# Four-layer graph network on one core: the last layer as all gathers, then all scatters, with the constant-row adds moved into it

## The chip, the cores and the metric

The kernel runs on one core of one Trainium2 chip. The metric is the device time of one execution in microseconds (us); of the kernel before, three runs took 3002.42, 3002.6 and 3011.61 us, so the median is 3002.6 us. The engines are named as the profile names them: PE (TensorE), DVE (VectorE), ACT (ScalarE), POOL (GpSimd), SP (SyncE, which here only issues DMAs and waits).

## The reference, cut to what matters

There are N = 100000 nodes with rows of 128 float32 values and E = 25000 edges, sorted by `dst`. Each of four layers reads `h = relu(layernorm(x))` and adds a graph layer's result to `x`. The last one is

```
def _L3_gnn_ref(x, src, dst, edge_weights, W1, b1, W2, b2):
    deg = jnp.maximum(segment_sum(ones, src), 1.0)
    coef = jax.lax.rsqrt(deg[src] * deg[dst]) * edge_weights
    agg = segment_sum(x[src] * coef[:, None], dst)
    h = jax.nn.relu(agg @ W1 + b1)
    return h @ W2 + b2
...
x = x + _L3_gnn_ref(h, ...)
```

A node that no edge reaches has `agg = 0`, so what the last layer adds to it is one constant row, `relu(b1) @ W2 + b2`. Nodes that an edge reaches ("end rows", at most 25000) need their own sum. The third layer is similar in that a node without an edge needs only its own row, so the kernel can finish those nodes early.

## The kernel before, in words

**Data.** Edges are worked in chunks of 512 (`ROW`, four groups `G` of 128 edges), 49 chunks in all (`CHUNKS`). Rows that an edge reaches are kept apart, one row per edge, behind the N rows of the tables `state` (input of layer 2) and `state3` (input of layer 3). Layers are numbered 0 to 3 in the code.

**Dense part.** A pass over all 100000 rows (`dense2_...`) computes layers 2 and 3 for nodes without an edge, as far as their own row allows, and stores the row of after layer 2 to `state3` and to `out`. What is missing in `out` for those nodes is the constant row of the last layer.

**The constant row.** `add_constant` (L799 to L808) adds it. The constant row stands 16 times side by side in `wide`, and one call is one DMA issued by POOL with an accumulate: 128 partitions of 16 rows, 1 MB, added to `out` in memory. 49 such DMAs (`WIDE_BLOCKS`) cover `out`. The first 16 (`EARLY_ADDS`) are issued in one go before layer 2, the other 33 inside layer 2. They also fall on the rows of nodes with an edge; those are overwritten by the last layer, which for this reason must scatter after all adds have landed (`constant_added`).

**Layer 2 on end rows.** POOL gathers the source rows of a chunk with four indirect DMAs (`gather_of`, L1180 to L1190) into one of four slots of `rows_ab`; a gather of chunk c waits until ACT has read the slot of chunk c - 4 (`taken`). In step n of `run_steps` POOL issues the gather of chunk n and then, if n - 4 is 16 or more, the add number n - 4. So adds 16 to 48 follow the gathers from chunk 20 on; the last four of them come after the last gather. SP loads the destination rows and the mask of each chunk and stores the chunk's result rows to `state3`. DVE does statistics, a scan (the segment sum), products and the final add, PE turns and multiplies, ACT normalises and copies. When the last result row has landed, SP raises `ends3_stored`.

**Layer 3 on end rows.** POOL waits for `ends3_stored` and for all adds, and then runs 57 steps: in step n the gather of chunk n (four indirect DMAs from `state3`) and the scatter of chunk n - 8 (four indirect DMAs from `rows_o` into `out`, L1347). SP loads a mask (128 KB) and the chunk's own rows (256 KB) per chunk. On DVE a chunk passes `stats`, `inverse`, `shift`, `weigh`, `sums` and, five steps after its statistics, `add` (L1375 to L1380), which adds the second product and the own rows into one of the four slots of `rows_o`, after the scatter of chunk c - 4 has landed (`l3_out`). ACT does the root, the relu and the hidden relu, PE the turn and two products. ACT's relu of chunk c needs DVE's `shift` of chunk c, which DVE does behind the statistics of chunk c + 1.

`hidden` is an on-chip array of 49 x 512 values per partition, one slice per chunk. Layers 0 and 1 use it; layers 2 and 3 of the kernel before do not.

The order of the work is written out by hand: each engine has its own list of stages with a lag in steps, and semaphores are the only link between engines.

Of the kernel before, what the change touches and what calls it, by code (L numbers as in the profile page):

```python
# [8 lines left out]
ALU = mybir.AluOpType  # L9
ACT = mybir.ActivationFunctionType  # L10

P = 128
G = 4
ROW = G * P
XW = P + 2
# [7 lines left out]
def run_steps(count, stages, slow_count=0):  # L23

    steps = max([count + s[0] for s in stages if len(s) == 2] + [2 * (slow_count + s[1]) + s[0] for s in stages if len(s) == 3])
    for n in range(steps):
        for *at, lag, stage in stages:  # L30
            if not at and 0 <= n - lag < count:
                stage(n - lag)
            if at and n % 2 == at[0] and 0 <= n // 2 - lag < slow_count:
                stage(n // 2 - lag)


def build_gnn(nc, x, src, dst, edge_weight, wself_t, wneigh_t, bias0, e1_src_t, e1_dst_t, e1_b, e1_g, e1_be,
# [3 lines left out]
    CHUNKS = -(-E // ROW)  # L41
# [10 lines left out]
    def dram(name, shape, dt=F32):  # L52
        return nc.dram_tensor(name, shape, dt, kind="Internal").ap()

    state = dram("state", (N + TILES * P, XW))
    state3 = dram("state3", (N + TILES * P, P))
# [17 lines left out]
    with ExitStack() as ctx:  # L74
        def sb(name, shape, dt=F32):
            return ctx.enter_context(nc.sbuf_tensor(name, shape, dt))
# [7 lines left out]
        banks = [ctx.enter_context(nc.psum_tensor(f"bank{i}", [P, ROW], F32)) for i in range(8)]  # L84
# [12 lines left out]
        hidden = sb("hidden", [P, max(CHUNKS * ROW, 26 * ROW + 2 * TILES * 4 + G * XW + P)])  # L97
# [64 lines left out]
        rows_o = sb("rows_o", [P, 4, G, XW])  # L162
# [44 lines left out]
        def wait(eng, count, value):  # L207

            eng.wait_ge(count.sem, count.base + value)
# [133 lines left out]
        def slice_of(ap, t, width):  # L343
            return ap[:, t * width:(t + 1) * width]
# [67 lines left out]
        def rows4(ap):  # L412
            return ap.rearrange("p (g d) -> p g d", g=G)

        x1_slots = [xin[:, i * ROW:(i + 1) * ROW] for i in range(4)] + [xin[:, 4 * ROW + i * G * XW:][:, 0:ROW] for i in range(4)]
# [132 lines left out]
        def index_of(table, t, g):  # L548

            at = t * G + g  # L550
            return bass.IndirectOffsetOnAxis(ap=table[:, at:at + 1], axis=0)

        def scan(v, t, op, mask_ring, bank, dest, scanned, read_by):

            mask_ring.wait(v, t)
            if t >= 2:
                wait(v, read_by, t - 1)
            if t >= 1:
                wait(v, scanned, t)
                begin = dest[:, 1 - t % 2, ROW - 1:ROW]  # L560
            else:
                begin = 0.0
            v.tensor_tensor_scan(dest[:, t % 2, :], mask[:, t % 4, :], bank, begin, ALU.mult, op).then_inc(scanned.sem, 1)
# [101 lines left out]
        EARLY_MAPS, EARLY_ADDS = 8, 16  # L665
# [131 lines left out]
        WIDE_BLOCKS = -(-N // (4 * ROW))  # L797
        assert N % (4 * G) == 0 and WIDE_BLOCKS <= CHUNKS

        def add_constant(pool, c):  # L800

            if c == 0:
                pool.wait_ge(wide_made, 1)
                for s in range(4):
                    pool.wait_ge(dense_out[s], 48 * len(range(s, BLOCKS, 4)))
            n = min(P, N // (4 * G) - c * P)
            if c < WIDE_BLOCKS:
                pool.dma_start(out_wide[c * P:c * P + n, :], wide[0:n, :], accum_op=ALU.add).then_inc(constant_added, 16)  # L808
# [352 lines left out]
        l2_in, l2_spilt, l2_back = Ring(gathered_a, 64, 1), Ring(rows_spilt, 16, 1), dense_in[0:8]  # L1161
# [19 lines left out]
        def gather_of(pool, rmax, source, width, gathered, taken):  # L1181

            def gather(c):
                s = c % 4
                if c >= 4:
                    wait(pool, taken, c - 3)
                for g in range(G):
                    pool.indirect_dma_start(out=rows_ab[:, s, g, 0:width], out_offset=None, in_=source,  # L1188
                                            in_offset=index_of(src_row_t[:, :], c, g),
                                            bounds_check=rmax, oob_is_err=False).then_inc(gathered[s], 16)  # L1190
            return gather

        def layer2_pool(pool, rmax):
            pool.wait_ge(rows_found, 16 * TILES)
            pool.wait_ge(ends2_stored, 1)
            run_steps(CHUNKS, [(0, gather_of(pool, rmax, state, XW, l2_in, l2_rows_s)), (4, lambda c: add_constant(pool, c) if c >= EARLY_ADDS else None)])

        both_ends, h_n = feat_b4[:, 2:4], feat_cd

# [137 lines left out]
        l3_in, l3_rows, l3_out = Ring(gathered_a, 64, 2), Ring(rows_back, 16, 1), Ring(stored, 64, 1)  # L1337
# [4 lines left out]
        def layer3_pool(pool, nmax, rmax):  # L1342
            def scatter(c):
                s = c % 4
                wait(pool, l3_ready, c + 1)
                for g in range(G):
                    pool.indirect_dma_start(out=out, out_offset=index_of(end_t[:, 1, :], c, g),  # L1347
                                            in_=rows_o[:, s, g, 0:P], in_offset=None,
                                            bounds_check=nmax, oob_is_err=False).then_inc(l3_out[s], 16)

            pool.wait_ge(ends3_stored, 1)
            pool.wait_ge(constant_added, 16 * WIDE_BLOCKS)
            run_steps(CHUNKS, [(0, gather_of(pool, rmax, state3, P, l3_in, l3_rows_s)), (8, scatter)])
            l3_out.wait_all(pool)

        def layer3_vector(v):
            ne = norm_e.begin("l3")

            def stats(c):
                l3_in.wait(v, c)  # L1360
                ne.moments(v, c, 0, rows_ab[:, c % 4])
                ne.spread(v, c)
                ne.between(v, c)

            def weigh(c):
                wait(v, l3_rows_s, c + 1)
                coef = slice_of(coef_t, c, G)
                v.tensor_tensor(na_h[:, c % 2], na_h[:, c % 2], coef.unsqueeze(2).to_broadcast([P, G, P]), ALU.mult).then_inc(l3_coef.sem, 1)  # L1368

            def sums(c):  # L1370
                wait(v, l3_turned, c + 1)
                scan(v, c, ALU.add, mask_in3, banks[c % 2][:, :], feat_a, scanned3, l3_mm1)

            def add(c):
                s = c % 4  # L1375
                wait(v, l3_mm2, c + 1)
                l3_rows.wait(v, c)
                if c >= 4:
                    l3_out.wait(v, c - 4)
                v.tensor_tensor(rows_o[:, s, :, 0:P], rows4(banks[4 + c % 2][:, :]), rows4(x1_slots[s]), ALU.add).then_inc(l3_ready.sem, 1)  # L1380

            run_steps(CHUNKS, [(0, stats), (1, lambda c: ne.inverse(v, c)), (3, sums), (0, lambda c: ne.variance(v, c)),
                               (1, lambda c: ne.shift(v, c)), (2, weigh), (5, add)])
# [153 lines left out]
        def _(pool):  # L1537
# [26 lines left out]
            for c in range(MAPS - CHUNKS, CHUNKS):  # L1564
                find_rows(pool, nmax, c)
            layer2_pool(pool, rmax)
            layer3_pool(pool, nmax, rmax)


# [315 lines left out]
```

## Time and profile before

| | us |
|---|---|
| median of three runs (3002.42, 3002.6, 3011.61) | 3002.6 |
| profiled execution, whole | 2998.89 |
| its span | 2997.1 |
| PE / DVE / ACT / POOL busy | 1830.2 / 2193.1 / 1880.0 / 2160.4 |

The span runs from the first to the last instruction of the core. The profile divides it into busy time of each engine, shows the chain of work that ended last, and gives for each group of instructions the mean duration and what ended the idle time before them. Matmuls are pipelined, so PE's busy time is not PE at its peak. "issue" is time in which an engine waited for nothing that the profile shows. A DMA's time "to landing" runs from its issue to its semaphore. The DMA share is the mean busy share of the 16 DMA engines; it can read a little over 1 where packets overlap.

### The profile page before, as it was taken

Reading aid. Unit: us, or ns where it says so; the run is one execution under the profiler, and the core shown is the slowest. Engines: PE = TensorE matmul, PEld = TensorE weight load, DVE = VectorE, ACT = ScalarE, POOL = GpSimd, SP = SyncE. Lnnn points to the kernel's source line nnn. Section 1 sums busy time; section 2 is a strip of 40 time slices with the busy share of each in tenths; the row PEclk is TensorE's granted clock in tenths of the full one; section 3 lists DMA queues with packets and bytes.
Section 4 is the critical chain, followed back from the end, with each engine's and each line's share of the span. In section 5 each row is a group of like instructions: output and inputs, shape, how many; then the busy total and the mean of one; then the engine's idle time right before and its main releaser. Section 6 shows DMA issues by size and latency. Waiting matters only on the chain. (4 is left out here: it accounts for less than half of the span.)

```text
span 2997.1 us, 41680 instructions
## 1 busy us (share of the span) xinstructions
PE 1830.2 (61%) x9549; PEld 1374.1 (46%) x9549; DVE 2193.1 (73%) x8759; ACT 1880.0 (63%) x5901; POOL 2160.4 (72%) x2020
## 2 busy tenths in 40 slices
PE   2768999876663666666666667442666653445453
PEld 1546666666662554454454542132655542222231
DVE  7998888676663999999999995584888874333332
ACT  1557999886662778888788788432777762222221
POOL 6775777688888777777777775776566637777777
PEclk9778999998897778788787788655888886555555
DMA  3768999666564788888887666983489983223221
GB/s 121 252 214 277 299 303 303 190 103 89 90 89 59 198 236 242 231 230 235 232 235 247 227 222 152 223 284 108 116 194 243 243 198 103 84 84 87 87 84 61
DMA packets 380339, 544.97 MB, mean 182 GB/s; under 512 B 66603, under 2 KB 195425, under 8 KB 373844
## 3 DMA queue, kind: packets, MB, share of 16 engines
q1 hardware_dynamic: 288382, 388.81, 42.2%
q0 software_dynamic: 91712, 153.49, 24.5%
q8 instruction: 80, 1.31, 0.2%
q14 instruction: 165, 1.35, 0.2%
HBM read 259.57 MB, written 284.10 MB: 181 GB/s over the span
## 5 line engine op out<-in xcount | busy, mean ns | idle before, releaser
L1188 POOL DMA_INDIRECT rows_ab<-state,src_row_t x392 | 396.6, 1012 | 253.7 <-issue 105.8
L757 POOL DMA_INDIRECT state<-rows_ab,end_t x196 | 306.1, 1562 | 75.3 <-issue 54.5
L245 DVE BATCH_NORM_STATS2 ne_stat<-rows_ab 128x6 f32<-128x128 f32 x392 | 85.3, 280 | 338.7 <-DMA rows_ab<-state,src_row_t 338.6
L917 PEld LDWEIGHTS bank<-m1w,feat_a 128*128 128x128 f32 x1568 | 234.8, 225 | 157.1 <-ACT feat_a L872 101.4
L917 PE MATMUL bank<-m1w,feat_a 128*128 128x128 f32 x1568 | 251.6, 312 | 84.8 <-ACT feat_a L872 74.5
L680 POOL DMA_INDIRECT src_row_t<-row_of,src_t x196 | 220.7, 1126 | 65.4 <-issue 65.4
L268 ACT ACTIVATE ne_small<-ne_small,eps_col 128x4 f32<-128x4 f32 (+1 forms) x147 | 43.4, 295 | 346.0 <-DVE ne_small L263 346.0
L284 ACT ACTIVATE na_h<-xin,nd_small 128x128 f32<-128x128 f32 x528 | 234.6, 624 | 37.7 <-DVE nd_small L277 37.7
L944 POOL DMA_INDIRECT rows_o<-state,src_t x196 | 198.7, 1014 | 76.0 <-issue 52.8
L595 POOL DMA_INDIRECT hidden<-e_rows,idx_t x196 | 195.4, 997 | 79.1 <-issue 59.4
L572 POOL DMA_INDIRECT hidden<-in_x,dst_e_t x196 | 195.1, 996 | 70.9 <-issue 58.8
L671 POOL DMA_INDIRECT row_of<-end_rows,end_t x196 | 201.2, 1027 | 59.7 <-issue 59.7
L954 POOL DMA_INDIRECT rows_o<-state,dst_t x196 | 199.4, 1018 | 59.8 <-issue 59.8
L644 PE MATMUL bank<-rows_ab,xin 128*128 128x196 f32 x784 | 167.5, 375 | 119.1 <-ACT xin L630 119.1
L1347 POOL DMA_INDIRECT out_x<-rows_o,end_t x196 | 197.1, 1005 | 59.7 <-issue 59.1
L1047 PE MATMUL bank<-feat_ends,e1s 128*128 128x512 f32 x98 | 99.2, 1116 | 216.7 <-issue 203.5
L644 PEld LDWEIGHTS bank<-rows_ab,xin 128*128 128x128 f32 x784 | 151.9, 218 | 130.5 <-ACT xin L630 117.9
L1409 PE MATMUL bank<-ident,na_h 128*128 128x128 f32 x196 | 51.3, 412 | 225.7 <-DVE na_h L1368 225.7
L1329 PE MATMUL bank<-m1w,feat_a 128*128 128x128 f32 x392 | 101.5, 350 | 131.1 <-DVE feat_b L1225 131.1
L284 ACT ACTIVATE na_h<-rows_ab,ne_small 128x128 f32<-128x128 f32 x392 | 160.9, 488 | 0.2
L245 DVE BATCH_NORM_STATS2 nd_stat<-xin 128x6 f32<-128x128 f32 x784 | 160.3, 277 | 0.0
L245 DVE BATCH_NORM_STATS2 nd_stat<-rows_ab 128x6 f32<-128x128 f32 x656 | 134.1, 276 | 34.9 <-DMA rows_ab<-state 34.9
(243 smaller groups left out, 6559.1 us busy)
## 6 DMA issues: line engine op xcount, KB each, us to landing
state<-rows_o SPq DMA_DIRECT2D x244, 260.0 KB, 4.0
state<-xin SPq DMA_DIRECT2D x195, 256.0 KB
out_x<-xin SPq DMA_DIRECT2D x195, 256.0 KB
out_x<-rows_ab POOLq DMA_DIRECT2D x48, 1024.0 KB, 10.7
rows_ab<-state SPq DMA_DIRECT2D x131, 260.0 KB
xin<-in_x SPq DMA_DIRECT2D x131, 256.0 KB
mask<-mask_line SPq DMA_DIRECT2D x196, 128.0 KB, 3.7
xin<-state SPq DMA_DIRECT2D x98, 256.0 KB, 2.6
```

Source lines behind the costliest of these rows:

```text
L245: last = v.bn_stats(self.stat[0:parts, t % 4, at * G + g, :], rows[0:parts, g, 0:P])
L284: last = nc.scalar.activation(out[0:parts, g, :], rows[0:parts, g, 0:P], ACT.Relu, bias=self.small[0:parts, t % 4, 6, col:col + 1], scale= ...
L595: pool.indirect_dma_start(out=slice_of(hidden, c * G + g, P), out_offset=None, in_=e_rows, in_offset=index_of(idx_t[:, :], c, g), bounds_c ...
L644: last = nc.tensor.matmul(pick_bank(c, g), hot[c % 2][k][:, g * P:(g + 1) * P], edge_table[:, k, :], start=(k == 0), stop=(k == 1))
L671: pool.indirect_dma_start(out=row_of, out_offset=index_of(end_t[:, 1, :], c, g), in_=end_rows[:, c * G + g:c * G + g + 1], in_offset=None, ...
L680: pool.indirect_dma_start(out=src_row_t[:, c * G + g:c * G + g + 1], out_offset=None, in_=row_of, in_offset=index_of(src_t[:, :], c, g), b ...
L757: pool.indirect_dma_start(out=state, out_offset=index_of(end_t[:, 0, :], c, g), in_=messages[c % 4][:, g, :], in_offset=None, compute_op=A ...
L917: last = nc.tensor.matmul(banks[2 + b % 2][0:n, g * P:(g + 1) * P], feat_a[:, b % 2, g * P:g * P + n], W["m1w"][:, :], start=True, stop=True)
L944: pool.indirect_dma_start(out=ends_s[:, s, g, :], out_offset=None, in_=state[0:N, :], in_offset=index_of(src_t[:, :], c, g), bounds_check= ...
L954: pool.indirect_dma_start(out=ends_d[:, s, g, :], out_offset=None, in_=state[0:N, :], in_offset=index_of(dst_t[:, :], c, g), bounds_check= ...
L1188: pool.indirect_dma_start(out=rows_ab[:, s, g, 0:width], out_offset=None, in_=source, in_offset=index_of(src_row_t[:, :], c, g), bounds_ch ...
L1347: pool.indirect_dma_start(out=out, out_offset=index_of(end_t[:, 1, :], c, g), in_=rows_o[:, s, g, 0:P], in_offset=None, bounds_check=nmax, ...
```

## The change

In layer 2 POOL no longer issues any adds. In layer 3 POOL first issues the gathers of all 49 chunks, and behind each of the first 33 of them one add (adds 16 to 48); then it waits until all 49 adds have landed; then it issues the scatters of all 49 chunks. DVE's `add` writes the final rows of chunk c to slice c of `hidden` instead of a slot of `rows_o`, and no longer waits for a scatter; the scatters read from `hidden`.

```
         def layer2_pool(pool, rmax):
             pool.wait_ge(rows_found, 16 * TILES)
             pool.wait_ge(ends2_stored, 1)
-            run_steps(CHUNKS, [(0, gather_of(pool, rmax, state, XW, l2_in, l2_rows_s)), (4, lambda c: add_constant(pool, c) if c >= EARLY_ADDS else None)])
+            run_steps(CHUNKS, [(0, gather_of(pool, rmax, state, XW, l2_in, l2_rows_s))])
...
                 wait(pool, l3_ready, c + 1)
                 for g in range(G):
                     pool.indirect_dma_start(out=out, out_offset=index_of(end_t[:, 1, :], c, g),
-                                            in_=rows_o[:, s, g, 0:P], in_offset=None,
+                                            in_=slice_of(hidden, c * G + g, P), in_offset=None,
                                             bounds_check=nmax, oob_is_err=False).then_inc(l3_out[s], 16)
 
             pool.wait_ge(ends3_stored, 1)
+            gather = gather_of(pool, rmax, state3, P, l3_in, l3_rows_s)
+            for c in range(CHUNKS):
+                gather(c)
+                if c + EARLY_ADDS < WIDE_BLOCKS:
+                    add_constant(pool, c + EARLY_ADDS)
             pool.wait_ge(constant_added, 16 * WIDE_BLOCKS)
-            run_steps(CHUNKS, [(0, gather_of(pool, rmax, state3, P, l3_in, l3_rows_s)), (8, scatter)])
+            for c in range(CHUNKS):
+                scatter(c)
             l3_out.wait_all(pool)
...
                 s = c % 4
                 wait(v, l3_mm2, c + 1)
                 l3_rows.wait(v, c)
-                if c >= 4:
-                    l3_out.wait(v, c - 4)
-                v.tensor_tensor(rows_o[:, s, :, 0:P], rows4(banks[4 + c % 2][:, :]), rows4(x1_slots[s]), ALU.add).then_inc(l3_ready.sem, 1)
+                v.tensor_tensor(slice_of(hidden, c, ROW), banks[4 + c % 2][:, :], x1_slots[s], ALU.add).then_inc(l3_ready.sem, 1)
```

## Rows read from the trace of the kernel before

**Rows 1.** Page, chain that ended last: shares of the span by engine.
```profile
POOL 20%; issue 7%; PE 3%; DVE 3%; ACT 3%; DMA 3%; DVEq 0%; ACTq 0%; POOLq 0%; SPq 0%
```

**Rows 2.** Busy time by stretch: stretch, length, busy us per engine, granted clock, DMA share, GB/s.
```profile
core 0: us, PE busy (x) PEld busy (x) DVE busy (x) ACT busy (x) POOL busy (x), PEclk, DMA share, GB/s
1850.00:1900.00 50.00, 37.65 (x68) 9.81 (x66) 26.28 (x40) 45.39 (x70) 38.14 (x39) 0.97 1.03 214
2102.27:2194.05 91.78, 59.56 (x383) 54.36 (x383) 81.21 (x314) 72.48 (x277) 47.84 (x48) 0.83 0.47 122
2194.05:2425.54 231.49, 142.03 (x898) 131.50 (x898) 188.95 (x729) 169.37 (x646) 142.81 (x141) 0.82 1.01 235
2425.54:2475.73 50.19, 26.95 (x177) 24.36 (x176) 32.85 (x107) 32.07 (x131) 8.68 (x9) 0.84 0.82 181
2475.73:2523.18 47.45, 14.86 (x69) 8.78 (x70) 23.46 (x92) 15.29 (x39) 36.49 (x36) 0.70 0.34 101
2528.39:2938.18 409.79, 199.87 (x585) 113.24 (x584) 153.45 (x508) 98.65 (x235) 314.66 (x312) 0.54 0.29 85
```

**Rows 3.** POOL in time order: start, length, instruction, idle before it and its releaser.
```profile
2187.28 0.99 POOL L1188 DMA_INDIRECT rows_ab<-state,src_row_t  x1 [3.19 <-ACT na_h L284]
2194.05 1.00 POOL L1188 DMA_INDIRECT rows_ab<-state,src_row_t  x1 [1.89 <-ACT na_h L284]
2198.96 1.02 POOL L808 DMA_DIRECT2D out_x<-rows_ab  x1
2354.31 1.06 POOL L1188 DMA_INDIRECT rows_ab<-state,src_row_t  x1 [0.94 <-ACT na_h L284]
2366.84 1.06 POOL L1188 DMA_INDIRECT rows_ab<-state,src_row_t  x1 [6.55 <-ACT na_h L284]
2430.51 4.62 POOL L808 DMA_DIRECT2D out_x<-rows_ab  x5
2475.73 1.13 POOL L1188 DMA_INDIRECT rows_ab<-state,src_row_t  x1 [40.60 <-SPq L1179]
...
2523.18 1.02 POOL L1347 DMA_INDIRECT out_x<-rows_o,end_t  x1 [0.30 <-issue]
2938.18 1.04 POOL L1188 DMA_INDIRECT rows_ab<-state,src_row_t  x1 [0.31 <-issue]
2943.45 1.02 POOL L1347 DMA_INDIRECT out_x<-rows_o,end_t  x1 [0.30 <-issue]
2989.55 0.98 POOL L1347 DMA_INDIRECT out_x<-rows_o,end_t  x1 [0.30 <-issue]
```

**Rows 4.** POOL by line, 2194.05 to 2425.54: count, busy us, mean ns, idle before.
```profile
L808 POOL DMA_DIRECT2D out_x<-rows_ab x28 | 28.5, 1019 | 0.1
```

**Rows 5.** DMA queues 1850 to 1900 (adds alone): packets, MB, share of 16 engines.
```profile
q0 software_dynamic: 1472, 10.67, 103.1%
```

**Rows 6.** DMA queues 2203 to 2405 (layer 2 with adds).
```profile
DMA packets 36315, 49.02 MB, mean 243 GB/s; under 512 B 3140, under 2 KB 31535, under 8 KB 33103
q0 software_dynamic: 6728, 32.68, 74.6%
q1 hardware_dynamic: 29567, 16.12, 28.7%
```

**Rows 7.** DMA queues 2100 to 2194 (layer 2 without adds), software queue.
```profile
q0 software_dynamic: 1575, 3.25, 14.5%
```

**Rows 8.** DMA queues 2530 to 2930 (layer 3).
```profile
q0 software_dynamic: 9728, 18.77, 15.3%
q1 hardware_dynamic: 11121, 15.21, 13.6%
```

**Rows 9.** Waits 2528.39 to 2938.18: who waited for whom, us, times, longest.
```profile
DVE ne_stat L245 <- DMA rows_ab<-state,src_row_t: 253.6, 39, 7.1
POOL rows_ab L1188 <- issue: 47.6, 156, 0.3
```

**Rows 10.** Adds of layer 2 (L808, 2190 to 2440), time to landing.
```profile
DMA to landing us min/median/max: 7.9/9.9/29.1
```

## The prediction

> **What bounds the kernel now.** I began with the page's chain of waits, since a change of order pays only where the chain runs. POOL and its issue gaps carry 27 of the 39 percent of the span that the chain lists [rows 1]. Next I cut the stretch that the change touches into stages [rows 2], taking the cuts from POOL's own order of time [rows 3].
>
> Layer 3, from 2475.73 to the end of the last scatter, 2989.55 + 0.98 = 2990.53, is 514.8 us long. In its steady part 312 POOL instructions, 39 chunks of four gathers and four scatters, take 409.79 us, 10.51 us a chunk, and POOL is idle only in the 0.3 us issue gaps: ahead of the gathers that is 47.6 us in 156 gaps, while DVE waits 253.6 us for gathered rows [rows 2, 9]. So POOL sets the pace; the DMA engines are at 0.29, DVE has 153.45 busy of 409.79, which is 3.9 us a chunk.
>
> In layer 2 POOL has slack: it waits for ACT in front of gather groups, 0.94 to 6.55 us in the rows shown [rows 3]. The trace holds a comparison of layer 2 with and without adds, since they begin behind the gather of chunk 20. From chunk 8 to chunk 20 (48 gathers, 12 chunks) it took 91.78 us, 7.65 a chunk, at a DMA share of 0.47; from chunk 20 to 48 (28 chunks) 231.49 us, 8.27 a chunk, at 1.01 [rows 2]. With adds the DMA engines are full.
>
> **The change part by part.** The sum is made against the profiled execution, 2998.89 us (span 2997.1 and 1.8 around it); it lies 3.7 us below the median of 3002.6, so I add the difference to the median at the end.
>
> *Adds out of layer 2.* 28 chunks go from 8.27 to 7.65 us: 28 x 0.62 = -17.3 us. POOL's own 28 x 1.02 us there [rows 4] were slack and give nothing. The tail behind the last gather (50.19 us [rows 2]) is a drain of six steps; five adds are issued in it [rows 3], but its stores wait for results, so I take nothing off. Bounds: 0, if the slower pace had other causes, and -42 us, if every step fell to the smallest I see, 2194.05 - 2187.28 = 6.77 us (28 x 1.50). I take the middle one, because 7.65 is the mean of twelve real steps of this same loop and 6.77 one of them.
>
> *Gathers of layer 3 without scatters between.* The stretch to 2523.18 is nine gather groups with no scatter yet: 47.45/9 = 5.27 us a chunk, no wait for ACT, though the ring of four slots was in use from the fifth on [rows 2, 3]. The last nine scatter groups, 2943.45 to 2989.55, are 35 steps of 1.317 us, 5.27 a chunk. Together 10.54, against 10.51 interleaved: splitting the halves earns nothing on POOL, which has the same 392 instructions.
>
> *33 adds on POOL.* They now stand on the engine that sets the pace: 1.02 us each without a gap in front [rows 4], so a chunk with an add takes POOL 5.27 + 1.02 = 6.29 us. 33 x 1.02 = +33.7 us is the floor of this term.
>
> *33 adds on the DMA engines.* Where adds ran nearly alone, 10.67 MB took 50 us at a share of 1.03 [rows 2, 5]: 4.9 us of all 16 engines for 1.05 MB. Layer 2 agrees: the software queue took 0.746 x 202 = 150.7 us for 25 adds and 25 gather groups; a gather group without adds is 0.145 x 94 / 12.25 = 1.1 us [rows 6, 7], which leaves 4.9 an add. In layer 3 a chunk's gather and scatter take 0.153 x 400 / 38.2 = 1.6 us, half of that 0.8 for the gather, and mask and row load 0.136 x 400 / 38.2 = 1.4 us [rows 8]. One chunk with add: 4.9 + 0.8 + 1.4 = 7.1 us, at the share of 1.03 that a full machine showed 6.9. By bytes: 1.05 + 0.26 + 0.26 + 0.13 = 1.70 MB at the 243 GB/s of layer 2 with adds [rows 6] is 7.0 us. I take 7.0, above POOL's 6.29, so the DMA engines bound this part. Gathers queue behind adds, and a gather group needs ACT's relu four chunks back; that ring lets three periods, 21 us, pass from gather to relu, of which 6.3 are issue and some 6 the work of DVE and ACT, which leaves 9 us for landing, about the median of an add in layer 2, 9.9 [rows 10]. That fits 7.0 closely and is why I hold a worse case open: 8.27, the pace that layer 2 had with adds.
>
> The Trainium skill, "DMA: Bandwidth & Descriptors", in "Anatomy of one DMA — SWDGE (gpsimd) path", puts the data part of a software-queue DMA at bytes over 436e3 us. By it an add is 2.4 us of transfer, the chunk about 4.6, and the adds would hide under POOL; the total would then be that of the second case below. The trace doesn't agree: 4.9 us an add in two stretches.
>
> *The sum of layer 3.* 33 x 7.0 = 231.0; the other 16 gather groups 16 x 5.27 = 84.3; the scatters 49 x 5.27 = 258.2. Together 573.5, against 514.8: +58.7 us. Bounds: +35.3 with POOL's 6.29 (207.6 + 84.3 + 258.2 = 550.1), +100.6 with 8.27 (615.4).
>
> *The moved wait.* The wait for `constant_added` now stands behind the last gather. Behind it on POOL are only the scatters. The last add is issued 16 gather groups, 84 us, earlier, against a longest landing of 29.1 [rows 10], so it costs nothing; at a later place of the adds it would cost up to one landing.
>
> *DVE's add.* 49 instructions write elsewhere with the same 128x512 shape, and lose a wait for scatters. DVE has 3.9 us busy of 10.5; even at 7.0 or 5.27 it isn't full, so 0. The first half must now deliver rows at 5.27 us a chunk, and the nine groups at the start show that the other engines kept that pace, the last of them with all stages running. Ends for this edit: 0 and +16, if the last 16 groups needed one us more each. SP's loads come sooner too; they are in the DMA sum. PE, ACT and DVE are then idle during the scatters, with no one waiting for them.
>
> *Net.* -17.3 + 58.7 = +41.4: 2998.9 + 41.4 = 3040.3 for an execution like the profiled one, and 3002.6 + 41.4 = **3044** against the median.
>
> **Rivals.**
> (B) The adds hide under POOL's issue in layer 3, 6.29 us a chunk. For it: queue packets can overlap, and DMA was at 0.34 in the gathers-only stretch. Against it: 4.9 us an add plus 2.2 of loads. Time: -17.3 + 35.3 = +18.0, 3021.
> (C) The ring starves. Gathers land late behind adds, DVE's statistics and so ACT's relu come late, and POOL waits for slots, with DMA idle in between: 8.27 us a chunk. For it: a step as long as 2354.31 to 2366.84 in layer 2, with 6.55 us of wait [rows 3], and the depth sum above has no reserve. Against it: layer 3 moves 0.26 MB less per chunk and has less DVE work. Time: -17.3 + 100.6 = +83.3, 3086.
> (D) Not slower: the relief of layer 2. Freed of adds, layer 2 runs at its shortest step of 6.77 us, -42.0, while layer 3 pays only POOL's +35.3: -6.7, 2996. For it: 6.77 us steps recur with and without adds. Against it: the twelve chunks without adds averaged 7.65. It decides from a layer 2 step below 8.27 - 35.3/28 = 7.01 us on, and only if (B) holds as well; with 7.0 us chunks in layer 3 even it leaves +17.
>
> **How the numbers follow.** Forecast 0.57, B 0.20, C 0.13, D 0.04, and 0.06 for what I haven't thought of. The time is 3044. The range leaves out D and the far end of C: from 3014, a little under B (a layer 2 step of 7.4 instead of 7.65 takes 7 us more off), to 3074, which is a chunk of 7.9 us in the first half. A measurement of this kernel can tell about 0.3% (9 us) from no change. Forecast, B and C are slower by more than that, with part of the unknown: 0.91; D and near misses are within it, 0.06; faster 0.03.
>
> **What would show it.** Right: layer 2 gather groups start every 7.6 us throughout with a DMA share near 0.5; in layer 3 the 33 chunks with adds are about 7.0 us apart, with waits of POOL for ACT (na_h) of some 0.7 us a chunk and a DMA share near 1; the following 16 are 5.3 apart with issue gaps only; then 196 scatters without a wait, some 258 us, DMA share under 0.2. Wrong: chunks with adds at 6.3 us and no wait of POOL (B); at 8 us with a DMA share clearly under 1 (C); layer 2 steps near 6.8 (D); a wait in front of the first scatter; or gather groups without adds slower than 5.5 us, which would mean that DVE, ACT or PE took over.

## The result and the profile after

The changed kernel took 3025.8 us (median of five runs, 3022.9 to 3027.8) against 3004.7 us (five runs, 3002.4 to 3014.2): 1.0064 of the time before, with a 95% interval of 1.0045 to 1.0084. It is about 20 us slower. The forecast had the direction right and twice the size, +41 us; its second case, adds hidden under POOL's issue (+18), came closest.

The page's chain of waits of the changed kernel, shares of the span by engine, answers to [rows 1]:

```profile
POOL 19%; issue 7%; PE 5%; DVE 4%; DMA 2%; ACT 2%; DVEq 0%; SPq 0%; ACTq 0%; POOLq 0%
```

POOL in time order in the changed kernel (start, length, instruction, idle before it and its releaser), the answer to [rows 3]. The rows are the gathers of chunks 0, 8, 20 and 48 of layer 2, then in the last layer gather 0, the first add, gathers 16, 30 and 33, the first scatter and the last:

```profile
2053.56 1.00 POOL L1188 DMA_INDIRECT rows_ab<-state,src_row_t  x1 [2.11 <-DMA src_row_t<-row_of,src_t]
2102.79 1.00 POOL L1188 DMA_INDIRECT rows_ab<-state,src_row_t  x1 [2.41 <-ACT na_h L284]
2194.89 1.00 POOL L1188 DMA_INDIRECT rows_ab<-state,src_row_t  x1 [1.87 <-ACT na_h L284]
2409.93 0.99 POOL L1188 DMA_INDIRECT rows_ab<-state,src_row_t  x1 [1.87 <-ACT na_h L284]
2457.83 0.99 POOL L1188 DMA_INDIRECT rows_ab<-state,src_row_t  x1 [43.00 <-SPq L1179]
2462.74 1.02 POOL L808 DMA_DIRECT2D out_x<-rows_ab  x1
2560.58 1.07 POOL L1188 DMA_INDIRECT rows_ab<-state,src_row_t  x1 [0.30 <-issue]
2652.78 1.07 POOL L1188 DMA_INDIRECT rows_ab<-state,src_row_t  x1 [0.55 <-ACT na_h L284]
2674.57 1.08 POOL L1188 DMA_INDIRECT rows_ab<-state,src_row_t  x1 [1.23 <-ACT na_h L284]
2761.03 1.02 POOL L1347 DMA_INDIRECT out_x<-hidden,end_t  x1 [0.30 <-issue]
3012.58 0.98 POOL L1347 DMA_INDIRECT out_x<-hidden,end_t  x1 [0.30 <-issue]
```

| stretch | before (profiled execution) | after | forecast of the difference | measured |
|---|---|---|---|---|
| first gather of layer 2 to first gather of the last layer | 2052.32 to 2475.73, 423.4 | 2053.56 to 2457.83, 404.3 | -17.3 | -19.1 |
| 33 chunks with adds | - | 216.7, 6.57 each | 231.0 | 14.3 less |
| 16 gather groups without adds | - | 86.5, 5.40 each | 84.3 | 2.2 more |
| 196 scatters | - | 252.5, 5.15 a chunk | 258.2 | 5.7 less |
| last layer, whole | 514.8 | 555.7 | +58.7 | +41.0 |
| last scatter's end to the span's end | 6.6 | 9.1 | 0 | +2.5 |

The busy time by stretch (columns as in [rows 2]), first the last layer's three parts, then two finer cuts of the first:

```profile
2457.83:2674.57 216.74, 130.15 (x414) 74.76 (x415) 114.43 (x396) 74.20 (x178) 173.42 (x166) 0.61 1.02 245
2674.57:2761.03 86.46, 62.51 (x248) 35.58 (x247) 65.47 (x217) 42.11 (x101) 64.41 (x65) 0.79 0.50 146
2761.03:3013.56 252.53, 17.93 (x77) 10.59 (x75) 12.36 (x26) 7.60 (x17) 193.09 (x196) 0.53 0.16 49
...
2462.74:2525.00 62.26, 23.90 (x84) 14.03 (x85) 27.29 (x105) 18.43 (x46) 50.39 (x49) 0.61 1.00 224
2590.00:2651.20 61.20, 41.39 (x135) 23.08 (x135) 35.09 (x117) 22.43 (x54) 49.93 (x47) 0.67 1.04 257
```

The DMA share reads 1.0 through the whole first part, as forecast, and yet POOL runs nearly at its own pace: 30 chunks in 2652.78 - 2457.83 = 194.95 us, 6.50 each, against the 6.29 that its instructions need, and only the last three chunks take 21.79 us, 7.26 each, with waits for ACT. DVE did wait for gathered rows, but the engine that sets the pace did not: a share of 1.0 didn't mean that POOL waited.

The waits on this part, 2462 to 2680 (who waited for whom, us, times, longest), say the same:

```profile
DVE ne_stat L245 <- DMA rows_ab<-state,src_row_t: 90.9, 30, 11.6
POOL rows_ab L1188 <- issue: 39.2, 129, 0.3
POOL rows_ab L1188 <- ACT na_h L284: 4.4, 4, 1.4
```

### The profile page after: what moved, and what is told of

It is laid out like the page before. It is cut to its first block and busy times, and to the rows that moved or that the text cites. A ratio compares the mean times of both kernels' runs of the same rounds, so it can differ in the third digit from the quotient of the medians.

```text
span 3022.7 us, 41680 instructions
## 1 busy us (share of the span) xinstructions
PE 1806.3 (60%) x9549; PEld 1361.8 (45%) x9549; DVE 2193.1 (73%) x8759; ACT 1880.1 (62%) x5901; POOL 2162.7 (72%) x2020
## 3 DMA queue, kind: packets, MB, share of 16 engines
q8 instruction: 80, 1.31, 0.2%
## 5 line engine op out<-in xcount | busy, mean ns | idle before, releaser
L680 POOL DMA_INDIRECT src_row_t<-row_of,src_t x196 | 225.3, 1149 | 64.2 <-issue 64.2
L1347 POOL DMA_INDIRECT out_x<-hidden,end_t x196 | 193.1, 985 | 59.7 <-issue 59.1
L1047 PE MATMUL bank<-feat_ends,e1s 128*128 128x512 f32 x98 | 99.3, 1116 | 216.7 <-issue 203.5
L284 ACT ACTIVATE nb_h<-rows_o,ne_small 128x128 f32<-128x128 f32 x392 | 156.6, 504 | 0.0
```

Of the source, the lines that this page charges most:

```text
L284: last = nc.scalar.activation(out[0:parts, g, :], rows[0:parts, g, 0:P], ACT.Relu, bias=self.small[0:parts, t % 4, 6, col:col + 1], scale= ...
L680: pool.indirect_dma_start(out=src_row_t[:, c * G + g:c * G + g + 1], out_offset=None, in_=row_of, in_offset=index_of(src_t[:, :], c, g), b ...
```

## Experiments

All compare with the kernel before on the same chip. "L2" is the time from the first gather of layer 2 to the first of the last layer, "L3" from there to the end of the last scatter, each from the one profiled execution.

| kernel | median us | of before (95%) | L2 | L3 |
|---|---|---|---|---|
| before | 3000.8 to 3006.4 in four groups | 1 | 423.4, 428.1, 433.4 | 514.8, 513.4, 516.9 |
| changed | 3025.8 | 1.0064 (1.0045 to 1.0084) | 404.3, 405.0 | 555.7, 555.3 |
| split_only | 3002.5 | 0.999 (0.9974 to 1.0006) | 426.9 | 509.2 |
| split_no_adds | 2977.6 | 0.9902 (0.9875 to 0.9929) | 407.0 | 510.8 |
| before_no_adds | 2977.2 | 0.9907 (0.9881 to 0.9933) | 405.0 | 515.7 |
| spread | 2997.4 | 0.997 (0.9956 to 0.9984) | 422.7 | 515.9 |
| after_half_bytes | 3017.3 | 1.0039 (1.0024 to 1.0055) | 404.3 | 547.1 |
| after_two_each | 3041.2 | 1.0112 (1.0095 to 1.0129) | 404.6 | 574.6 |
| after_no_loads | 3017.9 | 1.0037 (1.0026 to 1.0049) | 403.8 | 547.0 |
| after_all_49 | 3010.1 | 1.0018 (1.0004 to 1.0033) | 404.2 | 581.7 |
| split_spread | 2997.0 | 0.9975 (0.996 to 0.9989) | 421.6 | 509.5 |
| before_no_early | 2960.8 | 0.9859 (0.983 to 0.9888) | 427.7 | 514.9 |
| l2_all_49 | 2981.8 | 0.9931 (0.9908 to 0.9955) | 442.2 | 516.4 |
| l2_33_l3_16 | 2976.6 | 0.9911 (0.9888 to 0.9933) | 426.5 | 528.4 |

### The parts by themselves

The split without the move (the edit is against the changed kernel; `(...)` stands for arguments left out):

```
-            run_steps(CHUNKS, [(0, gather_of(pool, rmax, state, XW, l2_in, l2_rows_s))])
+            run_steps(CHUNKS, [(0, gather_of(...)), (4, lambda c: add_constant(pool, c) if c >= EARLY_ADDS else None)])
...
                 gather(c)
-                if c + EARLY_ADDS < WIDE_BLOCKS:
-                    add_constant(pool, c + EARLY_ADDS)
```

> Only the split: the last layer does all gathers, then all scatters from hidden, while the 33 adds stay in layer 2 where they were. Theory (the loss is the adds, which now stand on POOL): the split by itself is worth nothing, the same 392 POOL instructions at about 1.3 us each; time within 4 us of the kernel before, layer 3 about 515 us, gathers 5.3 and scatters 5.2 us a chunk. Rival (the split costs: without scatters between them the other engines can't keep up with the gathers, as the 5.40 us a chunk of the 16 add-free chunks hints): gathers at 5.4 us or more over the whole half, 5 to 10 us slower.

Measured: 0.999 of before, no difference that can be told. Its last layer took 509.2 us where seven kernels with the interleaved form took 513.4 to 516.9, and all the split kernels took 9.1 or 9.2 us from the last scatter's end to the span's end where the interleaved ones took 6.5 to 6.6. So in the traces the split earns 4 to 8 us in POOL's instructions (a gather group 5.24, a scatter 1.29 us) and gives 2.5 back at the very end; the medians can't tell the net of it from nothing. What fills the 2.5 us I didn't find. The rival fell: the add-free gathers took 5.24 us a chunk over all 49.

The changed kernel without its 33 adds (shown), and the kernel before without the same 33; both leave a part of the output unfinished:

```
-                if c + EARLY_ADDS < WIDE_BLOCKS:
-                    add_constant(pool, c + EARLY_ADDS)
-            pool.wait_ge(constant_added, 16 * WIDE_BLOCKS)
+            pool.wait_ge(constant_added, 16 * EARLY_ADDS)
```

> The changed kernel with the 33 adds of the last layer left out (their part of the output is missing). It prices the adds in the first half. Theory: what the 33 chunks took above 5.3 us goes, 33 x 1.27 = 42 us against the changed kernel, about 2983 us, equal to the kernel before without these adds. Rival (other loads or slow engines hold the first half): chunks stay at 5.7 us or more, gain under 28 us.

Measured: 48 us less than the changed kernel by the medians, 44.9 by the traces' last layer (555.7 - 510.8). An add in the first half costs 44.9/33 = 1.36 us, of which POOL's instruction is 1.02.

> The kernel before with the 33 adds of layer 2 left out (their part of the output is missing), gathers and scatters of the last layer interleaved as they were. It prices the adds in layer 2. Theory: layer 2 runs at 7.65 us a chunk throughout, 19 us less in all, about 2984 us, layer 3 unchanged at 515 us. Rival (part of the 19 us of the changed kernel's layer 2 is run to run scatter): gain under 12 us.

Measured: layer 2 405.0 us, and 28 us off the median. The theory had 19. The four runs of this kernel lie between 2975.3 and 2978.4 us, while those of the kernel before in the same group lie between 2997.5 and 3016.9. A single trace of the kernel before was thus a poor witness of what the adds cost it, so I took two more (before_again, before_third).

> The kernel before once more, for a second trace. Executions of it range from 2997 to 3017 us, those of the kernels without adds in layer 2 only over 5 to 8 us. Theory: adds at the limit of the DMA engines make layer 2 itself vary, so this trace shows a layer 2 pace with adds other than 8.27 us a chunk, slower if the whole time is above 3003, with the 7.65 of the add-free chunks and layer 3 unchanged. Rival: layers 2 and 3 take the same 938 us again and the difference lies before 2050 us.

> The kernel before a third time. So far its layer 2 took 423.4 and 428.1 us, its last layer 514.8 and 513.4. Expected: layer 2 again above 422, with the pace of its add-free chunks at 7.6 to 7.7; the two traces' difference of 4.7 us in layer 2 is what the adds at the limit of the DMA engines scatter by.

Measured: layer 2 took 428.1 and 433.4 us in them. POOL at the gathers of chunks 0, 20 and 48 of layer 2, and the first gather of the last layer, in the third execution of the kernel before:

```profile
2051.97 1.00 POOL L1188 DMA_INDIRECT rows_ab<-state,src_row_t  x1 [2.10 <-DMA src_row_t<-row_of,src_t]
2194.45 1.00 POOL L1188 DMA_INDIRECT rows_ab<-state,src_row_t  x1 [1.88 <-ACT na_h L284]
2434.45 1.06 POOL L1188 DMA_INDIRECT rows_ab<-state,src_row_t  x1 [3.96 <-ACT na_h L284]
2485.39 1.14 POOL L1188 DMA_INDIRECT rows_ab<-state,src_row_t  x1 [41.35 <-SPq L1179]
```

Between chunk 20 and 48, where the adds are, it is 240.0 us, 8.57 a chunk, against 8.27 in [rows 2] and 8.41 in the second; the add-free chunks stay at 7.64 to 7.77. With the DMA engines full, layer 2 scatters by 10 us from execution to execution, and the one on which the forecast rests was the fastest of the three. The mean of the three is 428.3, so the adds' exit is worth 428.3 - 404.6 = 23.7 us.

### What bounds a chunk with an add

Half the bytes for the same instructions; the same bytes for twice the instructions; and the same adds without the loads beside them. The first and the third give a wrong output; in the third DVE's waits for the missing loads are left out too:

```
# after_half_bytes
+                m = n if c < EARLY_ADDS else n // 2
+                pool.dma_start(out_wide[c * P:c * P + m, :], wide[0:m, :], accum_op=ALU.add)...
# after_two_each
+            for lo, hi in ([(0, n)] if c < EARLY_ADDS else [(0, n // 2), (n // 2, n)]) if c < WIDE_BLOCKS else []:
+                pool.dma_start(out_wide[c * P + lo:c * P + hi, :], wide[lo:hi, :], accum_op=ALU.add)...
# after_no_loads
-            run_steps(CHUNKS, [(0, mask_load(...)), (0, row_load(...))])
+            run_steps(4, [(0, mask_load(...)), (0, row_load(...))])
```

> The changed kernel with each of the 33 adds of the last layer covering only the first half of its partitions (the other half of those adds is left out): the same POOL instructions, half the DMA bytes. DMA need of a chunk falls to about 2.4 + 0.8 + 1.3 = 4.5 us, under POOL's 6.28. If POOL's own 1.02 us per add is nearly the whole price (theory, after the trace of the changed kernel), chunks go from a mean of 6.57 to 6.3 us and stay flat: 8 to 10 us less than the changed kernel, about 3016. If the DMA engines set the price (the theory of the forecast), chunks fall to 5.3 us: 40 us less, about 2985.

> The changed kernel with each of the 33 adds of the last layer issued as two DMAs of 64 partitions: the same bytes, twice the POOL instructions. POOL theory: a chunk with adds takes 5.27 + 2 x 1.02 = 7.3 us, 33 x 0.75 = 25 us more than the changed kernel, about 3050. DMA theory: POOL's part is hidden under the transfers, no change, 3023 to 3028.

> The changed kernel without SP's mask and row loads of the last layer from the fifth chunk on (stale data is used): 1.2 to 1.4 us less DMA work per chunk, POOL's work the same. If the DMA engines still cost the add chunks their 0.3 us above POOL's 6.28 (theory), that goes: 8 to 10 us less than the changed kernel, about 3016, and the waits of POOL for ACT among the last adds vanish. If the slower gather instructions of POOL (1.27 us for the second of a group, from the 14th add on) come from POOL itself, chunks stay at 6.5 and the gain is under 4 us.

POOL at gather 0 and gather 33 of the last layer, in that order for each kernel. Two DMAs per add:

```profile
2456.25 0.99 POOL L1188 DMA_INDIRECT rows_ab<-state,src_row_t  x1 [42.83 <-SPq L1179]
2696.51 1.09 POOL L1188 DMA_INDIRECT rows_ab<-state,src_row_t  x1 [0.30 <-ACT na_h L284]
```

Without loads:

```profile
2461.91 0.99 POOL L1188 DMA_INDIRECT rows_ab<-state,src_row_t  x1 [43.00 <-SPq L1179]
2669.43 1.08 POOL L1188 DMA_INDIRECT rows_ab<-state,src_row_t  x1 [0.31 <-ACT na_h L284]
```

Measured, per chunk with adds: 6.57 us in the changed kernel, 6.41 with half the bytes (8.6 us less in the last layer), 7.28 with twice the instructions (18.9 us more, 15 by the medians), 6.29 without the loads (8.7 us less). 6.29 is what POOL's five instructions take. So in the changed kernel POOL sets 6.29 of 6.57 us and the transfers the rest; all three runs have the POOL theory's sign and near its size, and the theory of the forecast, 40 us for half the bytes, fell. With half the bytes the chunks didn't fall to the expected 6.3, and 3.0 of the 8.6 us lie in the 16 add-free groups behind them (83.45 us, not 86.46). Of the 25 us expected of two_each, 23.5 came in the 33 chunks (240.26 us, not 216.74); the 16 groups and the scatters behind them took 4.6 us less than in the changed kernel, which leaves 18.9.

The DMA queues from 2590 to 2651 (packets, MB, share of 16 engines), in the changed kernel:

```profile
DMA packets 5139, 15.70 MB, mean 257 GB/s; under 512 B 1059, under 2 KB 2200, under 8 KB 3961
q0 software_dynamic: 2568, 12.16, 86.7%
q1 hardware_dynamic: 2569, 3.51, 17.5%
```

and without the loads:

```profile
DMA packets 2597, 12.70 MB, mean 208 GB/s; under 512 B 747, under 2 KB 747, under 8 KB 1350
q0 software_dynamic: 2595, 12.67, 101.9%
```

Without loads the software queue alone reads 101.9% of 16 engines while it moves 208 GB/s, and POOL never waits for it longer than 0.3 us. With the loads beside it the same queue moves as much a chunk (1.3 MB) at 86.7%, and the total is 257 GB/s. The time of its packets is thus 4.9 us of all 16 engines per MB alone (1.019 x 61 / 12.67) and 4.3 with the loads (0.867 x 61 / 12.16): shares measured in one mix don't add up to the need of another.

### Is a chunk's DMA need really 7 us, only put off?

The time to landing of the adds in the changed kernel (min/median/max), windows 2460 to 2490, 2520 to 2550, 2580 to 2610:

```profile
DMA to landing us min/median/max: 8.0/8.7/9.8
DMA to landing us min/median/max: 12.1/12.3/12.8
DMA to landing us min/median/max: 13.0/13.2/13.4
```

and of the mask loads, 2525 to 2590 and 2590 to 2651:

```profile
DMA to landing us min/median/max: 14.1/14.5/14.8
DMA to landing us min/median/max: 16.2/17.4/18.5
```

The adds stop getting later after some ten chunks, but the loads go on getting later until the last chunks. The test is a longer series: all 49 adds in the last layer.

```
-        EARLY_MAPS, EARLY_ADDS = 8, 16
+        EARLY_MAPS, EARLY_ADDS = 8, 0
```

> The changed kernel with no early adds: all 49 adds stand in the last layer's first half, one behind each gather. In the changed kernel the 33 adds ran at 6.50 us a chunk for 30 chunks and at 7.26 for the last three, with POOL waiting for ACT there. Theory (the DMA need of about 7 us a chunk was right and the slots of the loads and gathers only put it off for 30 chunks): chunks 0 to 30 at 6.5, chunks 33 to 48 at 7.0 to 7.3 us with waits for ACT in each. Rival (the need was overestimated, the last three chunks are a chance): 6.5 us throughout. The first costs 16 x 1.85 = 30 us more in the last layer than the changed kernel, the second 16 x 1.1 = 18 us.

POOL at gather 0 of layer 2, and at gathers 0, 30, 34 and 48 and the first scatter of the last layer of this kernel:

```profile
2012.46 1.00 POOL L1188 DMA_INDIRECT rows_ab<-state,src_row_t  x1 [8.64 <-SPq L1124]
2416.71 0.99 POOL L1188 DMA_INDIRECT rows_ab<-state,src_row_t  x1 [43.02 <-SPq L1179]
2610.12 1.07 POOL L1188 DMA_INDIRECT rows_ab<-state,src_row_t  x1 [1.28 <-ACT na_h L284]
2639.06 1.07 POOL L1188 DMA_INDIRECT rows_ab<-state,src_row_t  x1 [1.30 <-ACT na_h L284]
2732.89 1.07 POOL L1188 DMA_INDIRECT rows_ab<-state,src_row_t  x1 [0.53 <-ACT na_h L284]
2748.11 1.09 POOL L1347 DMA_INDIRECT out_x<-hidden,end_t  x1 [9.18 <-DMA out_x<-rows_ab]
```

Neither theory holds as it stood. The first thirty chunks took 6.45 us each; then four took 28.94/4 = 7.2, with waits for ACT; and the next fourteen 93.83/14 = 6.70. So the slots did put the need off, for some 29 chunks, and the three slow chunks of the changed kernel were no chance (the second execution of it shows the same), but the need that stays is 6.7 us, not 7.0: 1.70 MB at 254 to 257 GB/s. The forecast's 243 GB/s was layer 2's mix, which has stores to memory besides. The last layer took 26.0 us more than the changed kernel's, between the two figures expected.

The waits from 2639 to 2732 of this kernel show by which way the full queues reach POOL:

```profile
DVE feat_a L563 <- DMA mask<-mask_line: 38.5, 14, 2.9
POOL rows_ab L1188 <- ACT na_h L284: 10.8, 14, 1.3
```

and the chain that ended last from 2640 to 2735 (start, length, what; one turn of it, short pieces left out) goes in a circle:

```profile
2645.66 16.78 DMA mask<-mask_line
2662.52 0.16 DVE feat_a L563
2663.93 0.60 DVE na_h L1374
2664.53 0.61 DVE hidden L1384
2665.16 0.32 SPq L1112
2665.53 17.25 DMA mask<-mask_line
2682.85 0.51 DVE feat_a L563
```

DVE waits for the mask in every one of these chunks and never for gathered rows. SP issues its loads in order, so a mask load stands behind a row load that waits for DVE's `add` to free a slot; the mask then needs 17 us to land, and DVE's scan of that chunk needs the mask. One turn, 2645.66 to 2665.53, is 19.9 us, and the turns that follow are 20.3 and 20.0; at 6.70 us a chunk that is three chunks a turn. In the changed kernel from 2525 to 2590, where a mask landed in 14.5 us, the same circle is an estimated 14.5 + 3.1 = 17.6 us, shorter than three chunks of POOL's, 3 x 6.5 = 19.5; with 17.4 us, from 2590 on, it is 20.5 and longer. The circle is thus the loads', not the gathers behind the adds. Whether more slots for the loads would help for longer than a few more chunks isn't shown; the rate stays at 256 GB/s in this stretch.

Also seen: with the last add right ahead of the scatters, POOL waits 9.18 us for its landing, the price that the forecast named for that place; in the changed kernel it is 0.

> The changed kernel once more, for a second trace: layer 2 again 404 us and last layer 556 us within 2 us, since neither has adds that compete with full loads in layer 2; the mean of the 33 add chunks 6.5 to 6.6, the last three again above 7 us if the put-off DMA need is the cause, about 6.5 if they were a chance.

Measured: 3023.7 us, layer 2 405.0 and last layer 555.3, as expected within 1 us; the first 30 chunks at 6.48 and the last three above 7 again.

### Where an add is cheap

The first idea was to use the DMA engines' spare time in the whole of layer 2:

```
+            def spread_adds(c):
+                for i in range(late * c // CHUNKS, late * (c + 1) // CHUNKS):
+                    add_constant(pool, EARLY_ADDS + i)
...
-            run_steps(CHUNKS, [(0, gather_of(...)), (4, lambda c: add_constant(pool, c) if c >= EARLY_ADDS else None)])
+            run_steps(CHUNKS, [(0, gather_of(...)), (0, spread_adds)])
```

> The kernel before with the same 33 adds issued over all 49 steps of layer 2, two in three steps, instead of one in each step from the 20th on. Theory (adds cost layer 2 only by filling the DMA engines): one chunk needs 3.6 us of the 16 engines without and 8.5 with an add, so spread 3.6 + 0.67 x 4.9 = 6.9 us, under the 7.65 us that layer 2 takes anyway; most of the 19 us comes back, 2985 to 2992 us. Rival (each add delays the gathers queued behind it whatever the mean load): the cost per add stays at 0.6 us, no gain, 3000 to 3005 us.

> Adds spread over all 49 steps of layer 2 and the last layer in two halves without adds. By the traces of the two parts alone: layer 2 as in the spread kernel, last layer 4 to 6 us less (5.26 us a gather group and 1.29 us a scatter against 10.5 a chunk). Theory: the two add up, about 3 to 6 us under the spread kernel's 2997.4, ratio to the kernel before 0.995 to 0.997. Rival (the split earns nothing outside the scatter of executions): ratio 0.997 or more.

Measured: 0.997 and 0.9975 of the time before, 7.7 and 7.6 us by the medians; the split adds nothing beyond the noise. The theory of spare time held for a small part only, 8 of the 28 us that the adds cost by the medians: layer 2 takes 422.7 and 421.6 us, 18 and 17 above the 404.6 without adds, where the sum of shares (6.9 of 7.65 us) left room for all of it. An add costs 0.5 us there even though the DMA share is 0.90 to 0.91 between chunks 8 and 48, against 23.7/33 = 0.72 at one add in each chunk.

The all-49 kernel had shown something larger by accident: layer 2 began 41 us earlier. Three more runs on that. The first leaves the 16 early adds out of the output, and its wait for the constant row stands ahead of the first add of layer 2:

```
# before_no_early
-            for c in range(EARLY_ADDS):
-                add_constant(pool, c)
# l2_all_49
-        EARLY_MAPS, EARLY_ADDS = 8, 16
+        EARLY_MAPS, EARLY_ADDS = 8, 0
-            ... (4, lambda c: add_constant(pool, c) if c >= EARLY_ADDS else None)])
+            ... (0, lambda c: add_constant(pool, c))])
# l2_33_l3_16: no early adds, 33 over layer 2's steps, 16 behind the first 16 gathers of the split last layer
+                for i in range(33 * c // CHUNKS, 33 * (c + 1) // CHUNKS):
+                    add_constant(pool, i)
...
+                if c + 33 < WIDE_BLOCKS:
+                    add_constant(pool, c + 33)
```

> The kernel before with the 16 early adds left out (their part of the output is missing); POOL no longer waits for the wide row before it looks up row numbers. In the all-49 kernel layer 2 began at 2012.5 instead of 2053.6 us. Theory: that 41 us is the whole price of the early adds, 29.7 us of waiting for the wide row and 14.2 us of issue on the engine whose row lookups layer 2 waits for; layer 2 begins near 2012 and the time falls by 38 to 42 us, about 2965. Rival (something else in the all-49 kernel moved layer 2 forward): under 20 us.

> The kernel before with no early adds and all 49 adds in layer 2, one behind each gather; last layer interleaved. By the prices measured so far: early adds gone -41 us; layer 2 with an add in each step at the 8.3 to 8.6 us a chunk of the kernel before, 49 x 8.45 + some 30 us of tail = about 445 us instead of 428, +17. About -24, 2980 us. Rival (layer 2 with full DMA from its first step stalls more than the kernel before, which had 20 free steps): 8.9 us a chunk or more, 3000 or above.

> No early adds; 33 adds spread over layer 2, two in three steps; the last layer in two halves with 16 adds behind its first 16 gathers. By the prices measured: early adds -41; layer 2 as in the spread kernel, 422.7 instead of 428, -5; last layer by POOL's price 16 x 1.03 = +17 above the split kernel's 509, so +11. Together -35, about 2970 us, the best of all. Rival (the DMA backlog of the adds left from layer 2 reaches the last layer's gathers or the adds there cost 1.3 us and more as in the changed kernel's mean): -28 or less, 2977 or more.

POOL by line from 1780 to 2054 in the changed kernel, which has the early adds where the kernel before has them (count, busy us, mean ns, idle before and its releaser; the 16 adds run without a gap, 14.2/16 = 0.89 us each, so the mean of 3461 ns isn't that of one add):

```profile
L680 POOL DMA_INDIRECT src_row_t<-row_of,src_t x144 | 169.3, 1176 | 48.4 <-issue 48.4
L808 POOL DMA_DIRECT2D out_x<-rows_ab x16 | 14.2, 3461 | 29.7 <-DVE rows_ab L1749 29.7
```

Measured: the first gather of layer 2 stands at 2007.46 without the early adds, 45 us earlier than in [rows 3]'s kernel (2052.32 in its trace), and the median falls by 40 us. POOL's wait for the constant row ahead of the first add, 29.7 us, and the adds' issue, 14.2, are gone; the lookups of row numbers (L680) stand behind both and layer 2 waits for them. In return POOL now waits for SP's last store of layer 1 (9.45 us here, 8.64 in the all-49 kernel above), and some 4.5 of the 45 us were there before POOL came to the adds, by the scatter of executions.

With all adds in layer 2 the time is 0.9931 of before, 19 us less by the medians and 23 by the traces, where the sum said 24. With 33 in layer 2 and 16 in the last layer's first half it is 0.9911, 24 us less, where the sum said 35. Against the mean of the three traces of the kernel before, layer 2 begins 42.7 us earlier there (41 expected) and takes 1.8 less (426.5 us, where 422.7 were expected), the last layer 13.4 more (16 adds for 528.4 - 509.5 = 18.9 us over the split kernel, 1.18 each), and the 2.5 us at the end were forgotten in the sum; that makes -28.5. The other 4 us lie between the traces and the medians. By the medians it is the rival of this expectation, at most 28 us less, that came. This last kernel is still the fastest of those that leave nothing out.

## Why the prediction was right or wrong

- **What bounds the kernel, and the direction: right.** The last layer is POOL's, layer 2 isn't, and moving instructions from one to the other costs.
- **Adds out of layer 2, -17.3 us: right mechanism, the size came out short.** In the profiled pair it is 19.1; over three traces of the kernel before and two of the changed one 23.7. Of these some 20.6 are in the 28 chunks and 2.9 in the tail behind the last gather (50.8 us before, 47.9 after), a term that I had put at 0. The per-chunk difference of 0.62 us is 0.77 in the second trace and 0.80 in the third: the forecast took one execution's stretch at the DMA limit for the kernel's. The bounds (0 and 42) held it. The 7.65 us of the add-free chunks, on the other hand, came again: 7.68 in both traces of the changed kernel.
- **33 adds on the DMA engines, 7.0 us a chunk: this step failed.** It is 6.57 us, 14.3 us less in the sum, in three ways. The need is 6.7 us, since this mix moves at 254 to 257 GB/s and not at layer 2's 243. The loads of SP may run late by their slots, so for some 29 of 33 chunks POOL waits for no slot, and its 6.29 us count, with 0.2 more for longer gather instructions. I treated a need above POOL's pace as the pace from the first chunk on. And the wait that I named, gathers that queue behind adds until a gather slot is missing, isn't the one that came: in the slow chunks DVE waits for the mask of SP's queue, which lands after 17 us. The depth sum that I wrote down (21 us for three periods, 9 left for landing) was the piece that should have told me that the queue has to fill first; the adds took 13 us to land and POOL still didn't wait. Waits of POOL for ACT of 0.7 us a chunk, which I forecast for all 33, are what the all-49 kernel shows in its last fourteen chunks (10.8/14 = 0.8). The Trainium skill, "DMA: Bandwidth & Descriptors", "Anatomy of one DMA — SWDGE (gpsimd) path", gives bytes over 436e3 us for the data part, an estimate of 2.4 us for an add; by it I wrote down the case that came nearest, but by a wrong price, as it disagrees with the 208 GB/s of adds and gathers alone, 1.31 MB in 6.29 us. The Trainium skill, "Collectives: The Full Stack", "The bandwidth ceiling: the fold count and why AG ≠ RS ≠ AR", says of ReduceScatter that it runs at about half of AllGather because its add needs two source reads. If that holds for these adds, the estimate is twice 2.4, 4.8 us, and the 4.9 of [rows 5] agree; no run here tests that cause.
- **33 adds on POOL, +33.7: right.** 6.29 us a chunk is what the kernel without loads shows, and the first three chunks of every kernel with one DMA to an add (6.2 to 6.3), and doubling the instructions raised the last layer by 18.9 us.
- **The split earns nothing: right within 3 us.** It was 5.7 us less in the scatters (1.29 us each, while the forecast's 1.317 came from a stretch with two instructions of 1.4 to 1.5 us in 36), and 2.5 us more at the end. The 16 add-free gather groups took 2.2 us more than forecast; that is what the adds ahead of them left (POOL still waits 4.4 us for ACT at the first three), since the same groups took 83.3 us in split_only.
- **The moved wait and DVE's add, 0: right.** The first scatter starts 0.3 us behind the last gather's instruction.
- **The sum:** -23.7 + 40.5 (555.5 against 515.0, the mean of the three traces of the kernel before) + 2.5 = +19.3, and 21.1 by the medians. The forecast's +41.4 was too high by 18.2 in the last layer and 6.4 in layer 2, and too low by 2.5 at the end; the two large misses point the same way. The range held the time.
- **The rivals.** (B) at 3021 was the nearest, and a shorter series comes near its 6.29 us: the 16 adds of l2_33_l3_16 ran at 6.38 us a chunk. (C), starving at 8.27 us, didn't come about: even the slow chunks took 7.26. (D) needed a layer 2 step of 7.01 us; from chunk 20 on it was 7.68 to 7.70 in every kernel without adds there.

## What to carry to other kernels

Price an instruction by where it stands: the same 1 MB add cost 2.5 us each ahead of work that another engine waits for (40 us for 16, mostly a wait taken over by the whole queue), 1.2 to 1.4 on the engine that sets the pace, and 0.5 to 0.8 where that engine has slack. A DMA need a little above the pace of the issuing engine costs little until the buffers have filled, so compare the length of the series with the depth of the slots, of the loads on the other queue too. And where engines run at their limit, take two or three traces before you take a difference of 0.6 us a chunk from one.

## What the runs showed of the hardware

- A DMA share of 1.02 stood beside 208 GB/s in the part with adds when the loads were left out, and 1.04 beside 257 GB/s with them; here it said that packets were always in flight, not that POOL waited for them.
- A mask load of 128 KB took 14.5 us to land (median) from 2525 to 2590 and 17.4 from 2590 to 2651, while the adds beside it stayed at 12 to 13 us.
- The granted TensorE clock was higher where the gathers came faster. Its mean over a stretch, which lies between the levels of 1.2 GHz (0.5) and 2.4 GHz (1.0), was 0.54 in the interleaved last layer at 10.5 us a chunk [rows 2], 0.61 in the part with adds at 6.57, and 0.79 in the add-free gathers of the changed kernel at 5.4. POOL set the pace in these stretches, and no run prices the clock.
- In the part with adds some gathers (18 of 132) take 1.2 to 1.5 us instead of 1.0 though nothing waits; the mean of the 132 is 1.060 us. Without the loads none of the 132 does, mean 1.014, though the software queue is full there too. That is most of the difference between 6.29 and 6.50; what in the loads does it is open.
